# V's bias added to the finished prefix state, and both halves of the turned rows made from PSUM

## The edit

It does these things:

- ScalarE writes `n1_hi` in f16 straight from PSUM (`rows_high`) and VectorE makes `n1_lo` from PSUM and `n1_hi` in one operation (`rows_low`). The buffer `h32` and GpSimd's `norm_low` are gone; the PSUM bank is free once `n1_lo` is made.
- V of a prefix group is projected without its two bias matmuls. One matmul spreads V's bias over a bank, VectorE masks it (`mask_value_bias`), and after the last prefix group multiplies it by the sum of K and adds it to `pre_state`.
- The order of work on all engines, and of the loads, is another.

```diff
-            def norm_low(k):
-                pool.wait_ge(n1_hi_made, k + 1)
-                nc.gpsimd.tensor_tensor(n1_lo[:, ORDER[k]], h32[:, k % 2], n1_hi[:, ORDER[k]], ALU.subtract).then_inc(n1_lo_made, 1)
...
-            def copy_rows(k):
+            def rows_high(k):
                 act.wait_ge(n1_turned, k + 1)
-                if k >= 2:
-                    act.wait_ge(*rows_split(k - 2))
-                nc.scalar.activation(h32[:, k % 2], by_chunk(turn_bank["n", k]), ACT.Copy, scale=S_N).then_inc(h32_made, 1)
+                nc.scalar.activation(n1_hi[:, ORDER[k]], by_chunk(turn_bank["n", k]), ACT.Copy, scale=S_N).then_inc(n1_hi_made, 1)
...
-            def norm_high(k):
-                dve.wait_ge(h32_made, k + 1)
-                nc.vector.tensor_copy(n1_hi[:, ORDER[k]], h32[:, k % 2]).then_inc(n1_hi_made, 1)
...
+            def rows_low(k):
+                dve.wait_ge(n1_hi_made, k + 1)
+                nc.vector.scalar_tensor_tensor(n1_lo[:, ORDER[k]], by_chunk(turn_bank["n", k]), S_N, n1_hi[:, ORDER[k]], ALU.mult,
+                                               ALU.subtract).then_inc(n1_lo_made, 1)
...
+            def mask_value_bias():
+                dve.wait_ge(bias_spread, 1)
+                dve.wait_ge(s_mask, 16)
+                for u in range(2):
+                    r = slice(QF * u, QF * (u + 1))
+                    nc.vector.scalar_tensor_tensor(v_bias[r], ps_bias[r, :, QF * u:QF * (u + 1)], S_O / S_QKVG, mask[r, 0:DC, 0:QF],
+                                                   ALU.mult, ALU.mult).then_inc(v_bias_made, 1)
...
             def mask_prefix():
                 dve.wait_ge(pre_summed, PG)
-                nc.vector.tensor_tensor(pre_state[:], ps_pre, mask[:, 0:DC], ALU.mult).then_inc(pre_masked, 1)
+                nc.vector.tensor_tensor(pre_state[:], ps_pre, mask[:, 0:DC], ALU.mult).then_inc(pre_biased, 1)
+                dve.wait_ge(v_bias_made, 2)
+                nc.vector.tensor_tensor(bias_sum[:], ps_pre[:, :, QF:QF + 1].broadcast_to([P, DC, QF]), v_bias[:], ALU.mult).then_inc(bias_summed, 1)
+                dve.wait_ge(pre_biased, 1)
+                dve.wait_ge(bias_summed, 1)
+                nc.vector.tensor_tensor(pre_state[:, :, 0:QF], pre_state[:, :, 0:QF], bias_sum[:], ALU.add).then_inc(pre_masked, 1)
...
@@ PE: project
                 pe.wait_ge(*rows_split(POS[g]))
+                if cols == V and g < PG:
+                    products(n1_lo, wa_hi, stop=True).then_inc(sig, 1)
+                    return
                 products(n1_lo, wa_hi)
...
+            def spread_value_bias():
+                pe.wait_ge(bias_lo, 1)
+                pe.wait_ge(bias_added, 2)
+                pe.wait_ge(picks_made, 4)
+                nc.tensor.matmul(bank[3][:, 0:D], pick[:, 1], bias_a[:, 0], start=True, stop=True, skip_group_check=True).then_inc(bias_spread, 1)
```

The order, cut to what bears on the rows below (six fills go ahead of the first turn; the prefix mask comes behind the last rotation; the second norm's turns come among the fills):

```diff
@@ PE
             fill_first()
             fill_open()
             fill_open()
+            fill_open()
+            fill_open()
+            fill_open()
+            fill_open()
+            fill_open()
+            fill_open()
             turn_rows(0)
             fill_open()
             fill_open()
-            fill_open()
-            fill_open()
-            fill_open()
-            fill_open()
-            fill_open()
             turn_rows(1)
...
             turn_rows(5)
+            spread_value_bias()
             sum_prefix(0)
...
             fill_copied()
-            fill_copied()
+            turn_norm(0, 0)
+            turn_norm(0, 1)
             fill_copied()
...
             turn_output(1, 1)
-            turn_norm(0, 0)
-            turn_norm(0, 1)
@@ DVE
+            mask_value_bias()
             second_modulation(0)
...
             elu_one(7)
             rotate(8)
+            rotate(9)
             mask_prefix()
-            rotate(9)
             gate_num(0, 0)
...
+            normalise_second(0, 0)
+            normalise_second(0, 1)
             gate_num(1, 0)
...
             divide(1, 1)
-            normalise_second(0, 0)
-            normalise_second(0, 1)
```

More of the change, by code:

```diff
@@ L165, in block_kernel @@
         pre_state = sb("pre_state", [P, DC, QW])
+        v_bias = sb("v_bias", [P, DC, QF])
+        bias_sum = sb("bias_sum", [P, DC, QF])
         den = sb("den", [P, TILES, H])
@@ L192, in block_kernel @@
         w3_cut = [(by_rows if n >= UP_GATE_CUTS else by_experts)(w3, n) for n in range(CUTS)]
-        h32 = o[:].rearrange("p i s d -> p i (s d)").rearrange("p i (c t) -> p i c t", c=DC)
         bank = [ctx.enter_context(nc.psum_tensor(f"bank{i}", [P, 512], F32)) for i in range(8)]
@@ L211, in block_kernel @@
         ps_shift = [bank[b][:, 0:D] for b in (7, 3)]
+        ps_bias = bank[3][:, 0:D].rearrange("p (h v) -> p h v", h=DC)
         ps_up, ps_gate = [by_half(0), by_half(2)], [by_half(1), by_half(5)]
@@ L241, in block_kernel @@
             sem(f"ln1_{n}") for n in ("stats", "mean_var", "var_eps", "rstd", "neg_mean", "offset", "normalised")]
-        n1_turned, h32_made, n1_hi_made, n1_lo_first, n1_lo_made = [
-            sem(n) for n in ("n1_turned", "h32_made", "n1_hi_made", "n1_lo_first", "n1_lo_made")]
+        n1_turned, n1_hi_made, n1_lo_made = [sem(n) for n in ("n1_turned", "n1_hi_made", "n1_lo_made")]
         projected, rope_multiplied, rope_added, below_zero, minus_below_zero, exp_made, elu_made = [
             sem(n) for n in ("projected", "rope_multiplied", "rope_added", "below_zero", "minus_below_zero", "exp_made", "elu_made")]
+        bias_spread, v_bias_made, bias_summed, pre_biased = [sem(n) for n in ("bias_spread", "v_bias_made", "bias_summed", "pre_biased")]
         pre_summed, pre_masked = sem("pre_summed"), sem("pre_masked")
@@ L265, in block_kernel @@
         batch_tiles = lambda n: slice(TILES * BATCHES[n][0], TILES * (BATCHES[n][-1] + 1))
-        rows_split = lambda k: (n1_lo_made, k) if k else (n1_lo_first, 1)
+        rows_split = lambda k: (n1_lo_made, k + 1)
         turns = [("n", 0), ("n", 1)]
@@ L294, in _ @@
             load_x(ORDER[0])
+            load_x(ORDER[1])
             sp.dma_start(small[:], small_t).then_inc(s_small, 16)
-            load_x(ORDER[1])
+            load_x(ORDER[2])
+            load_x(ORDER[3])
             load_modulation(0)
-            load_x(ORDER[2])
             load_modulation(1)
-            load_x(ORDER[3])
             sp.dma_start(wa32[:, :, K], w_k.rearrange("p (c n) -> p c n", c=DC)).then_inc(s_wk, 16)
             sp.dma_start(wa32[:, :, V], w_v.rearrange("p (c n) -> p c n", c=DC)).then_inc(s_wv, 16)
+            load_x(ORDER[4])
             load_biases()
-            load_x(ORDER[4])
             load_x(ORDER[5])
             sp.dma_start(wa32[:, :, 2 * D:4 * D], w_qg.rearrange("p (c n) -> p c n", c=DC)).then_inc(s_wqg, 16)
-            load_x(ORDER[6])
+            sp.dma_start(wmod[:].rearrange("p c n -> p (c n)"), w_mod_b).then_inc(s_wmod_b, 16)
             load_rope(0)
-            sp.dma_start(wmod[:].rearrange("p c n -> p (c n)"), w_mod_b).then_inc(s_wmod_b, 16)
             load_x(ORDER[7])
             sp.dma_start(wf32[:, 0], w_up).then_inc(s_wf[0], 16)
+            load_x(ORDER[6])
             load_rope(1)
-            sp.dma_start(wf32[:, 2], w_down).then_inc(s_wf[2], 16)
             sp.dma_start(wmod_t2[:].rearrange("p c n -> p (c n)"), w_mod_t2).then_inc(s_wmod_t2, 16)
+            sp.dma_start(wo32[:].rearrange("p c n -> p (c n)"), w_out).then_inc(s_wo, 16)
             sp.dma_start(wf32[:, 1], w_gate).then_inc(s_wf[1], 16)
             sp.dma_start(mask[:].rearrange("p c n -> p (c n)"), mask_t).then_inc(s_mask, 16)
-            sp.dma_start(wo32[:].rearrange("p c n -> p (c n)"), w_out).then_inc(s_wo, 16)
             sp.dma_start(bo_rows[:], b_out.broadcast_to([P, D])).then_inc(s_wo, 16)
+            sp.dma_start(wf32[:, 2], w_down).then_inc(s_wf[2], 16)
             sp.wait_ge(first_made, 1)
@@ L408, in _ @@
             norm_factors(2)
-            norm_low(1)
             norm_factors(3)
-            norm_low(2)
             add_rope(0)
             add_rope(1)
-            norm_low(3)
-            norm_low(4)
             add_rope(2)
@@ L418, in _ @@
             norm_factors(4)
-            norm_low(5)
             add_rope(4)
+            output_weights()
             add_rope(5)
-            norm_low(6)
-            norm_low(7)
+            bias_residual(0)
+            bias_residual(1)
             add_rope(6)
             add_rope(7)
-            bias_residual(0)
             add_state(0, 0)
@@ L430, in _ @@
             add_state(0, 3)
-            output_weights()
             add_rope(8)
@@ L436, in _ @@
             add_state(1, 2)
+            inverse_std(0, 0)
             add_state(1, 3)
-            inverse_std(0, 0)
             inverse_std(0, 1)
-            bias_residual(1)
             inverse_std(1, 0)
@@ L593, in load_silu @@
                 nc.scalar.activation(table_use[:], silu_scale[:], ACT.Silu).then_inc(table_in, 1)
+            normalise(0)
```

(189 more changed lines are left out.)

## The computation

```python
h = _layernorm(x, axis=-1) * (1 + ca) + sa
k = heads(h @ Wk.T + bk); v = heads(h @ Wv.T + bv)      # q and g alike
k = elu(apply_rope(k)) + 1.0                            # q alike
# per chunk of 64 tokens:
S = S + jnp.einsum('bhtd,bhte->bhde', ki, vi)
Z = Z + ki.sum(axis=2)
num = jnp.einsum('bhtd,bhde->bhte', qi, S)
den = jnp.einsum('bhtd,bhd->bht', qi, Z)[..., None] + 1e-06
out = gi * num / den                                    # gi: sigmoid gate
x = x + ga * (out @ Wo.T + bo)
h = _layernorm(x, axis=-1) * (1 + cb) + sb
x = x + gb * ffn(h)                                     # ternary W_up, W_gate, W_down
```

## Where the time went without the edit

| what | value |
|---|---|
| time, median of 3 runs (lowest to highest) | 95.96 us (95.33 to 96.57) |
| the profiled execution: its own time / span of its slowest core | 95.26 us / 93.5 us |
| spans of the 8 cores | 92.7 to 93.5 us |
| TensorE matmul busy | 84.2 us (90%), 938 instructions |
| VectorE busy | 76.3 us (82%), 195 instructions |
| ScalarE busy | 61.2 us (65%), 108 instructions |
| GpSimd busy | 55.4 us (59%), 64 instructions |
| from 20 to 40 us: TensorE, VectorE, ScalarE, GpSimd | 20.0, 19.5, 18.6, 16.8 us |
| from 40 to 60 us: the same | 20.0, 19.0, 16.4, 14.8 us |
| granted TensorE clock | full speed in all 40 slices |

### One profiled run, no edit

How to read it: one execution, slowest core, us unless ns; L and a number is a source line. 1 busy time by engine, 2 the same in 40 slices (tenths; PEclk the granted TensorE clock), 3 DMA queues, 4 the chain that set the end, 5 groups by cost and what they waited for, 6 DMA issues and landing times.

```text
span 93.5 us, 2457 instructions; the slowest of 8 cores (92.7 to 93.5 us)
## 1 busy us (share of the span) xinstructions
PE 84.2 (90%) x938; PEld 72.9 (78%) x938; DVE 76.3 (82%) x195; ACT 61.2 (65%) x108; POOL 55.4 (59%) x64
## 2 busy tenths in 40 slices
PE   3308999899999999999999999999989999999960
PEld 3208996776888988888988897889968988888850
DVE  0195997999999999999879999999999775990560
ACT  5126284999899899999979847250764875964000
POOL 7233033599689859939898990685003148598420
PEclk9999999999999999999999999999999999999999
DMA  2979999999999300000000000000000000000033
GB/s 22 295 92 330 286 323 331 355 354 316 330 340 316 129 0 0 0 0 7 0 0 7 4 0 0 7 0 11 0 0 0 0 0 7 0 0 0 0 106 118
DMA packets 4419, 9.54 MB, mean 102 GB/s; under 512 B 436, under 2 KB 2100, under 8 KB 4024
## 3 DMA queue, kind: packets, MB, share of 16 engines
q1 hardware_dynamic: 4408, 9.40, 32.0%
HBM read 8.87 MB, written 0.52 MB: 101 GB/s over the span
## 4 chain that ended last, share of the span: by engine, by line
PE 81%; DVE 8%; DMA 4%; issue 2%; POOL 1%; ACT 1%; DVEq 0%
PE bank L1161 27%; PE bank L1330 8%; PE bank L1331 8%; PE bank L1130 7%; PE bank L1073 7%; PE bank L1174 5%; PE bank L1350 4%; PE bank L1348 4%; DMA x_sb<-in_x 4%; PE bank L1208 4%; PE bank L1105 2%; PE bank L1295 2%; DVE stats L687 2%; PE bank L1258 1%; PE bank L1229 1%
## 5 line engine op out<-in xcount | busy, mean ns | idle before, releaser
L356 POOL TENSOR_TENSOR turned<-turned 128x512 f32<-128x512 f32 x10 | 14.8, 1490 | 0.9 <-DVE turned L716 0.8
L1330 PE MATMUL bank<-n_hi,w 128*128 128x256 f16 x64 | 14.1, 272 | 0.3 <-DVE n_lo L922 0.3
L1331 PE MATMUL bank<-n_lo,w 128*128 128x256 f16 x64 | 14.1, 273 | 0.0
L362 POOL TENSOR_TENSOR n_lo<-o,n_hi 128x512 f16<-128x512 f32 x7 | 8.8, 1261 | 6.5 <-DVE n_hi L702 6.5
L1073 PE MATMUL bank<-mean_mat 128*128 128x128 f32 x66 | 11.2, 328 | 1.5 <-POOL mean_mat L332 1.5
L397 POOL TENSOR_TENSOR wa<-n 128x512 f16<-128x512 f32 x7 | 9.1, 1322 | 5.3 <-ACT n L588 5.3
L716 DVE TENSOR_TENSOR turned<-bank,rope 128x1024 f32<-128x1024 f32 x10 | 12.1, 1215 | 0.3
L1161 PE MATMUL bank<-wa_hi,n_hi 128*128 128x256 f16 x80 | 12.0, 273 | 0.0
L1161 PE MATMUL bank<-wa_hi,n_lo 128*128 128x256 f16 x80 | 12.0, 273 | 0.0
L1161 PE MATMUL bank<-wa_lo,n_hi 128*128 128x256 f16 x80 | 12.0, 273 | 0.0
L1073 PEld LDWEIGHTS bank<-mean_mat 128*128 128x128 f32 x66 | 10.3, 241 | 1.6 <-POOL mean_mat L332 1.5
(11 more groups left out here) (127 smaller groups left out, 199.3 us busy)
## 6 DMA issues: line engine op xcount, KB each, us to landing
x_sb<-in_x SPq DMA_DIRECT2D x8, 256.0 KB, 7.6
wf<-in_w_up SPq DMA_DIRECT2D x1, 1024.0 KB, 13.3
wf<-in_w_down SPq DMA_DIRECT2D x1, 1024.0 KB, 15.4
wf<-in_w_gate SPq DMA_DIRECT2D x1, 1024.0 KB, 18.6
wmod_t<-in_w_mod_a SPq DMA_DIRECT2D x2, 256.0 KB, 6.5
wa<-in_w_qg SPq DMA_DIRECT2D x1, 512.0 KB, 8.5
wmod<-in_w_mod_b SPq DMA_DIRECT2D x1, 512.0 KB, 9.2
wmod_t<-in_w_mod_t SPq DMA_DIRECT2D x1, 512.0 KB, 16.5
```

Source lines behind the costliest of these rows:

```text
L356: nc.gpsimd.tensor_tensor(pairs(rot[:, u % 2]), pairs(rot[:, u % 2]), pairs(neg[:, u % 2])[:, :, ::-1], ALU.add)\
L362: nc.gpsimd.tensor_tensor(n1_lo[:, ORDER[k]], h32[:, k % 2], n1_hi[:, ORDER[k]], ALU.subtract).then_inc(n1_lo_made, 1)
L1330: nc.tensor.matmul(dst[:, e], w[:, c, ee], h2_hi[:, i, c], start=c == 0, stop=False)
L1331: last = nc.tensor.matmul(dst[:, e], w[:, c, ee], h2_lo[:, i, c], start=False, stop=c == DC - 1)
```

## A guess before measuring

The prediction took TensorE to bound the kernel where the change acts, almost without idle time between 20 and 60 us. Sum: 95.96 - 1.3 - 0.6 + 1.0 = 95.1 us, between 93.0 and 97.6.

## On the chip

The edit cost 1.4% of the run time.

The changed kernel takes 97.16 us (median of 4 runs, 96.93 to 97.37) beside 96.26 us for the kernel before (4 runs on the same chip, 95.33 to 96.97). The ratio is 1.0138, with a 95% interval of 1.0094 to 1.0181: slower by 1.4%, about 1.3 us. The ratio compares fast runs alone, and the run of 96.97 us is a slow one, so it isn't the quotient of the two medians. The forecast was a gain of 0.9 us. In the profiled executions the spans are 94.4 to 95.3 us, where they were 92.7 to 93.5 us.

The account below looks back on a forecast made before the run.

Parts of the forecast that it names:

- the two savings on TensorE: TensorE's path: 1.3 us from twelve bias matmuls gone and one added, up to 0.6 us from six fill matmuls moved forward.
- the new wait: TensorE at the finished prefix state, ahead of the numerator's matmuls: charged at 1.0 us.
- Twelve bias matmuls less, one more: 1.3 us off the path: V's projections of six prefix groups on TensorE: two bias matmuls each go, about 0.117 us apiece, 1.3 us less.
- Six fills moved into an idle stretch: 0.6 us off the path, if the weights have arrived by then: Fills moved ahead of the first turn, where TensorE idles 4.2 us: about 0.1 us each, up to 0.6 us saved.
- Eight low halves on VectorE at 0.685 us: Turned rows: VectorE's eight two-operation reads of PSUM, priced like the gate product, replace eight casts of 0.42 us.
- Product and sum about 0.5 us with their handovers, and a new wait of 1.0 us at the prefix state: Prefix state: last rotation now precedes the mask, product and sum follow it, about 0.5 us; TensorE is charged 1.0 us.
- less contention with GpSimd: VectorE before the numerator: with idle time before 20 us, should give back most of some 3.5 us of delay.
- The way to the other side: Numerator waits the full 3.5 us, TensorE saves only 1.3 us: 98.2 us; chance 0.24 for slower by over 2%.
- VectorE's backlog: VectorE's added work up to the prefix state, making that some 3.5 us later if nothing else gave.

## Review

### Why the forecast gain was a loss

The forecast was 95.1 us, 0.9 us faster than before; the changed kernel was 1.3 us slower, ratio 1.0138 (1.0094 to 1.0181). The measured 97.16 us lies within the range that was given, 93.0 to 97.6, but the direction is wrong: the two savings on TensorE, 1.9 us together, were counted in full and mostly didn't reach the end, and the new wait was 1.6 us and not 1.0.

**The main cause is the new handling of V's bias at the prefix state.** With the bias back in the projections and everything else of the change kept, the kernel took 95.09 us, ratio 0.9923; so the bias handling costs 2.1%, some 2 us. It has two parts of about 1 us each:

- **The last sum was held up by GpSimd.** It adds 128 columns and took 1.41 us; the mask and the product just ahead of it took 0.29 and 0.28. Of the three it was alone in reading both its operands from SBUF, and GpSimd's last two rotations (SBUF to SBUF) ran from 52.84 to 55.35 us. The sum began at 54.09, with the second of them, and ended at 55.50, when that was over. With the masked state kept in PSUM, so that the sum reads PSUM and SBUF, it took 0.30 us beside the same rotations, and the kernel 96.04 us, ratio 1.0029: the hold costs 1.1% of the time. With the sum left out the ratio was 0.9985. By the Trainium skill (SBUF — State Buffer, section "Who interferes with whom") VectorE and GpSimd share a port pair, and a VectorE instruction with two inputs in SBUF contends with a GpSimd instruction that reads SBUF, the later one blocking until the other is done. The three cases here agree: 1.41 us beside the second rotation, 0.69 us beside a shorter rest of a GpSimd operation, 0.30 us with one input in PSUM.
- **What TensorE saved was mostly not on the path.** The other 1.1% (1.0029 against 0.9923) is what the masked bias (0.61 us on a full VectorE), the product, the unhindered sum and their handovers cost together, less whatever the twelve matmuls give back; it was not split between them. With V's bias of the prefix left out altogether, twelve matmuls less and nothing more, the gain over the kernel with the bias in the projections was 0.3%, with intervals that overlap, not the 1.3 us that they take.

Point by point:

- *Twelve bias matmuls less, one more: 1.3 us off the path.* This step failed. They are gone and took 1.3 us, but VectorE was busy 21.7 of the 22 us from 15 to 37 us (21.2 before), and TensorE ran into its queue: 0.4 and 1.5 us of waiting for the low half. With the bias left out altogether, TensorE reached one low half 0.75 us earlier and started its products at the same time, 35.84 us. The chain of waits before named TensorE for 81% of the span; that said who ended last, not how close VectorE stood behind. One core of the changed kernel shows the same. There TensorE waited 2.0 us up to 12.3 us for the rows of the shift; from 14 to 16 us its granted clock was 0.50 (1.2 GHz, the lower of its two levels), and four products took 1.06 us and not 0.61. It waited 0.7 us for the low half where the others waited 1.8 to 2.0, and started the numerator at 54.71 us, the second earliest of the eight. The time that TensorE lost there did not show at the numerator.
- *Six fills moved into an idle stretch: 0.6 us off the path, if the weights have arrived by then.* The size came out about right at first, by luck, and was lost afterwards. The trace has two matmul rows for each fill (66 rows of 33 fills), so 0.1 us a row makes 1.2 us and not 0.6; in the median core the fills ended 1.9 us earlier (11.4 and 13.3 us). But the condition wasn't met: seven of eight cores then waited 0.4 to 2.3 us for V's weights or for the rows of the shift that VectorE makes, where none had waited before. So the matmuls of the shift, next in line, began 0.75 us earlier (12.5 and 13.2 us). With a turn of rows of 0.44 us moved ahead of it, the first projection started at 14.2 us in both kernels. What TensorE was ahead by then went into the waits for the low half. The move of the fills wasn't run alone.
- *Eight low halves on VectorE at 0.685 us.* The price was right: 0.684 us. Both halves from PSUM alone, in the old order, made the kernel slower by 0.6%; with the new order, and the bias untouched, the two gained 0.8%. VectorE's greater load made no large loss of this part.
- *Product and sum about 0.5 us with their handovers, and a new wait of 1.0 us at the prefix state.* The place was right and the size was off: the wait was 1.6 us, as the sum took 1.41 us and not some 0.2. The prediction counted less contention with GpSimd as a gain, by GpSimd's total, and didn't look at what GpSimd would be doing at the moment of the sum.
- *The way to the other side.* It was named as VectorE's backlog not being given back, with a wait of 3.5 us at the numerator and 98.2 us. The direction was right; the waits stood in two places (1.9 us for the low half and 1.6 us for the prefix state), and the end was 97.16 us. The larger part of the second, 1.1 us, is the hold by GpSimd, which is no backlog.

How much of the 0.61 us of the masked bias reaches the end by itself wasn't tried, nor was the masked bias at a place where VectorE has room, nor the new order by itself.

### What to carry to other kernels

When two engines are both nearly full, what one of them saves is worth only what the other leaves it: take the saving up to the next point where the other engine's output is needed, and price the other's new work in full. An operation that goes between a finished sum and the matmul that waits for it is to be judged by what the neighbour engine runs in that very microsecond; look at the timeline there, not at total busy time. If such an operation of VectorE has both inputs in SBUF and GpSimd is busy on SBUF, leave one of them in PSUM: here that brought 1.40 us down to 0.30. Work that is moved into an idle stretch gains only as much as what comes next can start earlier: here the fills ended 1.9 us earlier and the next matmuls began 0.75 us earlier.

### What the hardware showed that was not expected

- VectorE's addition of 128 columns took 1.40 us on all eight cores with both inputs in SBUF beside a GpSimd rotation, and 0.30 us with one in PSUM. It ended 0.15 us after the GpSimd operation did (55.50 and 55.35 us), and 0.16 us after another one in the old order (55.13 and 54.97). A trace shows such a hold as busy time of VectorE, not as idle time: no wait is listed for it, and only the length beside that of like operations tells.
